# Row factors on VectorE, final scalings over three engines, and one run of squares for the last batch

## The diff under test

VectorE computes the second row factor itself, right after the reciprocal, and all final scalings become `y * rs + nmr`. The two small GpSimd products go. A table says which engine scales each chunk: two VectorE, one GpSimd, one ScalarE for the first twelve batches, then mostly GpSimd. GpSimd issues the affine of batch p + 3 ahead of the scaling of batch p. In the last batch ScalarE takes its four squares with a root after each pair and no scaling between them, and the factors are made by pairs.

```diff
+        scaled_by = ["VVPA"] * (B - 4) + ["VPPA", "VPPP", "VPPV", "VPVA"]
+        def finals(engine, p, chunks=C):
+            return sum(row.count(engine) for row in scaled_by[:p]) + scaled_by[p][:chunks].count(engine)
...
 (SyncE, store_rows)
-                sp.wait_ge(fin_done, FIN_DVE * (p + 1))
-                sp.wait_ge(fin_a, FIN_ACT * (p + 1))
+                for engine, done in (("V", fin_v), ("A", fin_a), ("P", fin_p)):
+                    if finals(engine, p):
+                        sp.wait_ge(done, finals(engine, p))
...
 (GpSimd)
-                nc.gpsimd.tensor_tensor(nm[q][:, :], s1[q][:, :], minus_share[:, :], ALU.mult).then_inc(nm_done, 1)
...
-                nc.gpsimd.tensor_tensor(nmr[q][:, :], nm[q][:, :], rs[q][:, :], ALU.mult).then_inc(nmr_done, 1)
...
+            def final(p):
+                q = p % 2
+                pool.wait_ge(nmr_done, p + 1)
+                for c in range(C):
+                    if scaled_by[p][c] == "P":
+                        y = slot(row_slot(p), c)
+                        nc.gpsimd.tensor_scalar(y, y, rs[q][:, c:c + 1], nmr[q][:, c:c + 1], ALU.mult, ALU.add).then_inc(fin_p, 1)
             pool.wait_ge(coef_done, 2)
-            for j in range(B):
-                if j + 2 < B:
-                    affine(j + 2)
-                negative_means(j)
-                if j:
-                    over_deviations(j - 1)
+            affine(2)
+            for p in range(B):
+                if p + 3 < B:
+                    affine(p + 3)
+                final(p)
...
 (ScalarE, rows_last)
                 for c in range(C):
-                    if c == 2:
-                        final(B - 2)
                     act.wait_ge(summed, C * (B - 1) + c + 1)
                     nc.scalar.activation(squares[c], ..., ACT.Square, ..., accum_out=ssq[1][:, c:c + 1])
-                    act.wait_ge(sq_done, C * (B - 1) + c + 1)
-                    nc.scalar.activation(sd[1][:, c:c + 1], ssq[1][:, c:c + 1], ACT.Sqrt, ...)
+                    if c % 2:
+                        act.wait_ge(sq_done, C * (B - 1) + c + 1)
+                        nc.scalar.activation(sd[1][:, c - 1:c + 1], ssq[1][:, c - 1:c + 1], ACT.Sqrt, ...)
...
 (VectorE)
             def final(p):
                 q = p % 2
-                dve.wait_ge(nm_done, p + 1)
                 dve.wait_ge(rs_done, p + 1)
-                for c in range(FIN_DVE):
-                    nc.vector.tensor_scalar(slot(row_slot(p), c), slot(row_slot(p), c), nm[q][:, c:c + 1], rs[q][:, c:c + 1],
-                                            ALU.add, ALU.mult).then_inc(fin_done, 1)
+                nc.vector.scalar_tensor_tensor(nmr[q][:, :], s1[q][:, :], -1.0 / H, rs[q][:, :], ALU.mult,
+                                               ALU.mult).then_inc(nmr_done, 1)
+                dve.wait_ge(nmr_done, p + 1)
+                for c in range(C):
+                    if scaled_by[p][c] == "V":
+                        y = slot(row_slot(p), c)
+                        nc.vector.tensor_scalar(y, y, rs[q][:, c:c + 1], nmr[q][:, c:c + 1], ALU.mult, ALU.add).then_inc(fin_v, 1)
...
+            final_last(0)    # reciprocal, nmr and the V chunk of chunks 0 and 1
+            final_last(1)    # the same for chunks 2 and 3
```

More of the change, by code:

```diff
@@ L108, in build @@
         eps = sb("eps", [P, 1])
-        minus_share = sb("minus_share", [P, C])
-        row_stats = sb("row_stats", [P, 6, 2, C])
-        s1, nm, ssq, sd, rs, nmr = ([row_stats[:, t, q] for q in range(2)] for t in range(6))
+        row_stats = sb("row_stats", [P, 5, 2, C])
+        s1, ssq, sd, rs, nmr = ([row_stats[:, t, q] for q in range(2)] for t in range(5))
         weight = xsum[:, 0:2 * E * B].rearrange("p (s e b) -> p s e b", s=2, e=E)
@@ L132, in build @@
         ident_set = sem("ident_set")
-        share_set = sem("share_set")
         table_loaded = sem("table_loaded")
@@ L151, in build @@
         summed = sem("summed")
-        nm_done, sq_done, sd_done, rs_done = sem("nm_done"), sem("sq_done"), sem("sd_done"), sem("rs_done")
-        nmr_done = sem("nmr_done")
-        fin_done, fin_a = sem("fin_done"), sem("fin_a")
+        sq_done, sd_done, rs_done, nmr_done = sem("sq_done"), sem("sd_done"), sem("rs_done"), sem("nmr_done")
+        fin_v, fin_a, fin_p = sem("fin_v"), sem("fin_a"), sem("fin_p")
         stored = sem("stored")
@@ L159, in build @@
         FIRST = 2
-        FIN_DVE = 3
-        FIN_ACT = C - FIN_DVE
         BY_CHUNK = 3
@@ L239, in _ @@
                 for c in range(C):
[L240 to L243, removed]
+                    engine = scaled_by[p][c]
+                    sp.wait_ge({"V": fin_v, "A": fin_a, "P": fin_p}[engine], finals(engine, p, c + 1))
                     sp.dma_start(out_by4[order[p], :, c * H:(c + 1) * H], slot(row_slot(p), c)).then_inc(stored, 16)
@@ L252, in _ @@
                                     pattern=[[-1, P]], channel_multiplier=1).then_inc(ident_set, 1)
-            nc.gpsimd.memset(minus_share[:, :], -1.0 / H).then_inc(share_set, 1)
             def load_w(i, first=False, last=False):
@@ L312, in affine @@
                                             ALU.mult, ALU.add).then_inc(aff_p, 1)
[L314 to L320, removed]
-                nc.gpsimd.tensor_tensor(nm[q][:, :], s1[q][:, :], minus_share[:, :], ALU.mult).then_inc(nm_done, 1)
[L323 to L328, removed]
-                nc.gpsimd.tensor_tensor(nmr[q][:, :], nm[q][:, :], rs[q][:, :], ALU.mult).then_inc(nmr_done, 1)
-            pool.wait_ge(share_set, 1)
-            pool.wait_ge(coef_done, 2)
-            for j in range(B):
-                if j + 2 < B:
-                    affine(j + 2)
-                negative_means(j)
-                if j:
-                    over_deviations(j - 1)
+            def final(p):
[5 more added lines that the diff above has]
+                        nc.gpsimd.tensor_scalar(y, y, rs[q][:, c:c + 1], nmr[q][:, c:c + 1], ALU.mult, ALU.add).then_inc(fin_p, 1)
+            pool.wait_ge(coef_done, 2)
+            affine(2)
[3 more added lines that the diff above has]
+                final(p)
         @block.scalar
@@ L444, in final @@
                 q = p % 2
[L445 to L449, removed]
+                act.wait_ge(nmr_done, B + 1 if p == B - 1 else p + 1)
+                for c in range(C):
+                    if scaled_by[p][c] == "A":
+                        y = slot(row_slot(p), c)
+                        nc.scalar.activation(y, y, ACT.Identity, bias=nmr[q][:, c:c + 1],
+                                             scale=rs[q][:, c:c + 1]).then_inc(fin_a, 1)
             def rows(p):
@@ L473, in rows_last @@
                                          scale=-float(H), accum_out=ssq[1][:, c:c + 1]).then_inc(sq_done, 1)
-                    act.wait_ge(sq_done, C * (B - 1) + c + 1)
-                    nc.scalar.activation(sd[1][:, c:c + 1], ssq[1][:, c:c + 1], ACT.Sqrt, bias=eps[:, 0:1],
-                                         scale=1.0 / H ** 3).then_inc(sd_done, 1)
+                    if c % 2:
+                        act.wait_ge(sq_done, C * (B - 1) + c + 1)
+                        nc.scalar.activation(sd[1][:, c - 1:c + 1], ssq[1][:, c - 1:c + 1], ACT.Sqrt, bias=eps[:, 0:1],
+                                             scale=1.0 / H ** 3).then_inc(sd_done, 1)
             act.wait_ge(coef_done, 1)
@@ L484, in _ @@
                 rows(p)
-                final(p - 1)
+                if "A" in scaled_by[p - 1]:
+                    final(p - 1)
             rows_last()
+            final(B - 1)
         @block.vector
@@ L738, in deviations @@
                 if p >= 2:
-                    dve.wait_ge(fin_a, FIN_ACT * (p - 1))
+                    dve.wait_ge(fin_a, finals("A", p - 2))
+                    dve.wait_ge(fin_p, finals("P", p - 2))
                 nc.vector.reciprocal(rs[q][:, :], sd[q][:, :]).then_inc(rs_done, 1)
@@ L743, in final, with final_last @@
                 q = p % 2
-                dve.wait_ge(nm_done, p + 1)
                 dve.wait_ge(rs_done, p + 1)
-                for c in range(FIN_DVE):
-                    nc.vector.tensor_scalar(slot(row_slot(p), c), slot(row_slot(p), c), nm[q][:, c:c + 1], rs[q][:, c:c + 1],
-                                            ALU.add, ALU.mult).then_inc(fin_done, 1)
+                nc.vector.scalar_tensor_tensor(nmr[q][:, :], s1[q][:, :], -1.0 / H, rs[q][:, :], ALU.mult,
+                                               ALU.mult).then_inc(nmr_done, 1)
+                dve.wait_ge(nmr_done, p + 1)
+                for c in range(C):
+                    if scaled_by[p][c] == "V":
+                        y = slot(row_slot(p), c)
+                        nc.vector.tensor_scalar(y, y, rs[q][:, c:c + 1], nmr[q][:, c:c + 1], ALU.mult, ALU.add).then_inc(fin_v, 1)
+            def final_last(h):
+                cs = slice(2 * h, 2 * h + 2)
+                dve.wait_ge(sd_done, B + h)
+                if not h:
```

(13 more changed lines are left out.)

## The computation

```python
scores = x.mean(axis=1) @ router_w + router_b
top1 = jnp.argmax(scores, axis=-1)
out = jnp.einsum('bnm,bmk->bnk', adj, jnp.einsum('bnh,bhk->bnk', x, expert_w[top1]))
# mean, var: over all rows of the batches that share an expert
y = (out - mean[top1]) * rsqrt(var[top1] + 1e-5) * gamma[top1] + beta[top1]
r = x + relu(y)
result = (r - r.mean(-1)) / jnp.sqrt(r.var(-1) + 1e-5)
```

## The kernel as it stood

| | before |
|---|---|
| median of 3 runs | 444.38 us (444.37 to 445.52) |
| profiled execution | 443.74 us, span 441.9 us |
| PE, DVE busy | 401.8 us, 356.6 us |
| ACT, POOL busy | 236.3 us, 126.8 us |
| HBM read, written | 68.18 MB, 16.78 MB |

### Its profile

One profiled execution on the slowest core, in us unless ns is written; L12 is line 12 of the kernel. 1 busy time (PEld: TensorE's weight loads), 2 busy tenths in 40 slices (PEclk: granted clock), 3 DMA queues, 4 the chain that ended last, 5 costly groups with the idle time before them and its releaser, 6 DMA issues.

```text
span 441.9 us, 6736 instructions
## 1 busy us (share of the span) xinstructions
PE 401.8 (91%) x1912; PEld 336.4 (76%) x1912; DVE 356.6 (81%) x827; ACT 236.3 (53%) x481; POOL 126.8 (29%) x160
## 2 busy tenths in 40 slices
PE   8999999999999999999999999999999997555640
PEld 8887888888888888888888888888888886445630
DVE  3788697878787878787878787878788489999995
ACT  5536254545454545454545454545452406899995
POOL 0040524040404040404040403030300005999960
PEclk9999999999999999999999999999999999989785
DMA  7920743525252525252525252525252754899998
GB/s 296 362 105 1 268 162 142 190 96 190 95 190 95 190 95 190 95 190 95 190 95 190 95 190 95 190 95 190 95 190 95 274 213 188 295 415 426 425 420 292
DMA packets 13260, 85.09 MB, mean 193 GB/s; under 512 B 1600, under 2 KB 1600, under 8 KB 3392
## 3 DMA queue, kind: packets, MB, share of 16 engines
q1 hardware_dynamic: 10944, 68.18, 40.6%
q0 software_dynamic: 2304, 16.78, 10.7%
HBM read 68.18 MB, written 16.78 MB: 192 GB/s over the span
## 4 chain that ended last, share of the span: by engine, by line
PE 79%; DVE 15%; issue 2%; DMA 2%; ACT 1%; DVEq 0%; POOLq 0%; POOL 0%; SPq 0%
PE bank L769 27%; PE bank L771 26%; PE bank L770 26%; DVE arena L732 7%; DVE arena L747 5%; DMA arena<-adj_t_dram 2%; DVE alo L497 1%; DVE arena L673 1%; PE bank L776 0%; DVE xlo L497 0%; ACT router_rows L472 0%; DVE row_stats L740 0%; PE bank L900 0%; ACT arena L448 0%; DVE bn_parts L585 0%
## 5 line engine op out<-in xcount | busy, mean ns | idle before, releaser
L769 PE MATMUL bank<-ahi,xhi 128*128 128x512 f32 x256 | 101.5, 396 | 0.5 <-DVE alo L497 0.5
L771 PE MATMUL bank<-ahi,xlo 128*128 128x512 f32 x256 | 99.9, 390 | 0.0
L770 PE MATMUL bank<-alo,xhi 128*128 128x512 f32 x256 | 99.7, 389 | 0.0
L769 PE MATMUL bank<-thi,whi 128*128 128x512 f32 x240 | 93.6, 390 | 0.0
L771 PE MATMUL bank<-thi,wlo 128*128 128x512 f32 x240 | 93.5, 389 | 0.0
L770 PE MATMUL bank<-tlo,whi 128*128 128x512 f32 x240 | 93.4, 389 | 0.0
L263 POOL DMA_DIRECT2D arena<-w_dram x16 | 9.2, 576 | 265.0 <-issue 265.0
L377 ACT ACTIVATE thi<-bank 128x512 fp32r<-128x512 f32 x64 | 37.7, 596 | 79.3 <-PE bank L771 78.8
L536 DVE TENSOR_TENSOR tlo<-bank,thi 128x512 fp32r<-128x512 f32 x64 | 43.5, 687 | 29.4 <-ACT thi L377 29.4
L497 DVE TENSOR_TENSOR xlo<-arena,xhi 128x512 fp32r<-128x512 f32 x64 | 42.4, 718 | 27.9 <-ACT xhi L346 22.8
L366 ACT ACTIVATE whi<-arena 128x512 fp32r<-128x512 f32 x60 | 32.9, 620 | 56.7 <-DMA arena<-w_dram 56.7
(11 more groups left out here) (96 smaller groups left out, 537.7 us busy)
## 6 DMA issues: line engine op xcount, KB each, us to landing
arena<-x_dram SPq DMA_DIRECT2D x32, 1024.0 KB, 4.8
arena<-w_dram POOLq DMA_DIRECT2D x16, 1024.0 KB, 5.1
arena<-adj_t_dram SPq DMA_DIRECT2D x15, 1024.0 KB, 4.8
out_dram<-arena SPq DMA_DIRECT2D x13, 1024.0 KB, 8.3
out_dram<-arena SPq DMA_DIRECT2D x12, 256.0 KB, 3.4
router_rows<-router_dram SPq DMA_DIRECT2D x1, 1026.0 KB, 11.8
arena<-adj_t_dram SPq DMA_DIRECT2D x2, 512.0 KB, 7.1
gamma_beta<-gamma_beta_dram SPq DMA_DIRECT2D x1, 16.0 KB, 8.4
```

Of the source, the lines that this page charges most:

```text
L769: nc.tensor.matmul(dst, shi, mhi, start=start, stop=False)
L770: nc.tensor.matmul(dst, shi, mlo, start=False, stop=False)
L771: return nc.tensor.matmul(dst, slo, mhi, start=False, stop=stop)
```

## On the chip

The edit hardly moved the run time (+0.15%).

| | before | after |
|---|---|---|
| median of 20 runs | 444.68 us (443.82 to 445.60) | 445.38 us (445.22 to 445.70) |
| ratio | | 1.0015, 95% interval 1.0009 to 1.0022 |
| profiled execution, span | 443.74 us, 441.9 us | 445.28 us, 443.6 us |
| affine of one batch to the next, mean of ten | 4.05 us | 4.31 us |
| VectorE has ended its sums and turns to batch 12 (before: first scaling; after: the product) | 425.38 us | 427.65 us |

The change made the kernel slower by 0.7 us. The forecast was 442.9 us, faster; the measured time lies inside the stated range, near its slow end. The profiled execution of before is one of its quicker ones (443.74 us against a median of 444.68 us), so the two spans differ by more than the medians, 1.7 us.

A forecast was written before the change was run, and what follows sets the result against it. The prediction took VectorE, ScalarE, GpSimd and the DMA engines as full, with room only at the end: 444.38 us less 1.5 us of regained DMA time, no loss on GpSimd, gives 442.9 us, range 441.3 to 445.6 us.

The forecast's parts named there:

- VectorE, ScalarE, GpSimd and the DMA engines are all full in the middle: Last stage, from 371 us: all full, DMA share 1.03, so freeing VectorE mid-stage buys nothing by itself.
- GpSimd's five passes of a batch: GpSimd, twelve batches: four affines and one added scaling at 0.75 us each, 3.76 us before the surplus.
- the surplus: GpSimd's batch: 0.43 us from VectorE's scalings beside it; two thirds, 0.29 us, stay as three scalings become two.
- the two small products: Taken from GpSimd in each batch: 0.38 + 0.28 = 0.66 us saved there.
- The strongest way to the other side: GpSimd's passes stay at 0.86 us or slow, last affine 2.4 us later, about 446 us; slower by over 0.3%: 0.15.
- the class within 0.3%: Whole kernel: measured time within 0.3% of before, chance 0.33; faster by more had 0.52, slower by more 0.15.
- The last chunk is ready about 2.3 us sooner: Kernel's end: ScalarE loses scalings of batches 13 and 14 and two roots, VectorE two last-batch scalings; 2.3 us sooner.
- 1.5 us of unused DMA time: From 430 us on: of 2.05 us unused DMA time, about 1.5 us come back before stores meet the DMA rate.

The follow-up runs named there:

- the first kernel: Batches 0 to 11 as in the kernel before the change, batches 12 to 15 and the end as in the changed kernel; 444.47 us, ratio to before 0.9991.

## Afterwards

### Why the prediction was wrong

**The main cause.** The change lengthened the period of the middle batches (from the affine of one batch to that of the next) from 4.05 us on average (3.94 us where nothing fell out of step) to 4.31 us, some 2.6 us over ten batches. The shorter end took only part of that back, and the kernel became 0.7 us slower (445.38 against 444.68 us). With the new middle and the old end the time was 446.59 us against 444.63 us of before, 2.0 us slower. The period is that long because VectorE's product (the second row factor, 128x4 elements) and its scalings on one side and GpSimd's passes (each one instruction over a chunk of 128x512) on the other make each other wait.

VectorE works almost without a break in all these kernels, and its sums and the reciprocal take 2.50 to 2.51 us a batch in each. The rest of its batch moves with what GpSimd runs beside it (us, start to start, one batch without disturbance from each trace):

| kernel | product | scalings | period |
|---|---|---|---|
| before | none | 1.43 (three) | 3.94 |
| after the change | 0.50 | 1.31 (two) | 4.31 |
| after, product left out | none | 1.58 (two) | 4.08 |
| after, GpSimd's scaling left out | 0.19 | 1.31 (two) | 4.00 |
| after, that scaling given to VectorE | 0.19 | 2.22 (three) | 4.91 |

Product, scalings and the 2.50 us make the period. Undisturbed, the product needs 0.19 us and a scaling 0.46 us, which would make a batch of VectorE 2.50 + 0.19 + 0.92 = 3.61 us after the change (an estimate from the traces); GpSimd's five bare passes are 3.76 us. So 0.5 us and more of the 4.31 us are waits.

**Step by step.**

- *VectorE, ScalarE, GpSimd and the DMA engines are all full in the middle.* Right by the trace (VectorE and GpSimd 5.00 of 5 us, ScalarE 4.97, DMA share 1.03 at 400 to 405 us), and it should have been a warning: what moves from one full engine to another must be priced with its waits.
- *GpSimd's five passes of a batch take 0.75 us each, and two thirds of the surplus that VectorE's scalings had added: 3.76 + 0.29 = 4.05 us against 4.10 us, no loss.* This step failed. The five bare passes are 3.76 us. The surplus was mis-sized: instead of 0.29 us it was 0.17 us in the four affines (3.17 to 3.18 against 3.01 us) and 0.29 us in the scaling (1.04 against 0.75 us), 0.46 us, and 0.1 us of waiting for the factor comes on top: 4.31 us. The step also summed GpSimd's passes alone, while VectorE's stream was as full and grew as well.
- *The term that was left out is VectorE's product of the factor.* The prediction counted the two small products as taken from GpSimd and never priced the one put on VectorE. It stood in the sum at nothing. The product took 0.47 us a batch in the middle, against 0.16 us where no GpSimd pass ran: it ended only when GpSimd's pass did (423.81 and 423.80 us). With the product left out, the period was 4.08 us and the time 442.89 us: the prediction's 4.05 us and 442.9 us, for a kernel without it. That kernel lacks the product in the last batches too, and its other engines wait for the reciprocal instead, 0.7 us earlier in the batch, so not all of the 2.5 us is the product's in the middle, and the agreement of the time is in part luck.
- *The strongest way to the other side, that GpSimd's passes stay at 0.86 us and the last affine comes 2.4 us later.* Its sizes are what came: four affines of 3.17 us and a scaling of 1.04 us make 4.21 us, 0.84 us a pass, with 0.1 us of waiting for the factor, and the last affine ended at 428.1 us instead of 425.7 us. That GpSimd alone then sets the period is not what the trace shows: the chain of waits stays on VectorE, whose product and scalings the passes hold up. Its time, 446 us, was 0.6 us too high. The measured change, 0.15%, lies in the class within 0.3%, which had a chance of 0.33, and the measured time inside the range of 441.3 to 445.6 us; the direction and the reason forecast were wrong.
- *The last chunk is ready about 2.3 us sooner, since ScalarE and VectorE have less to do at the end.* Right in kind, but smaller: from VectorE's turn to batch 12 (425.38 us before, 427.65 us after) to the last scaling it took 12.6 us before and 10.8 us after, 1.7 us less. Since that turn came 2.3 us later, the last chunk was 0.55 us late. The last batch had collisions too: its two half products, of 128x2 elements, took 0.54 and 0.46 us beside GpSimd's scalings.
- *With the chunks sooner, 1.5 us of unused DMA time come back.* The reverse. From 425 us to the end the DMA engines left 4.0 us unused (shares of 0.54, 0.83 and 0.90 over 5, 5 and 8.6 us), where before it were 2.2 us (0.97, 0.87 and 0.80 over 5, 5 and 7 us); the 1.8 us between them are about the 1.7 us by which the span grew. They stood nearly idle at 425 us and at 429 to 431 us, waiting for the last chunks of batches 11 and 12 to be scaled (425.52 and 430.01 us). The chunks behind them came closer together, and the span ran 5.1 us past the last scaling (443.6 and 438.49 us) instead of 4.0 us.

**One cause or two.** Both moves cost. With GpSimd's scaling in the middle left out the period was 4.00 us and the time 442.37 us; with the product left out, 4.08 us and 442.89 us. The first of these also frees the product of GpSimd's pass (0.15 us instead of 0.47 us), so the two shares are not to be added up. But giving the scaling back to VectorE while the product stayed there did not restore the kernel before: the period went to 4.91 us and the time to 452.77 us, since GpSimd waits for the factor ahead of its next affines, and they then start together with VectorE's three scalings, which take 2.30 us instead of 1.51 us. What a piece costs depends on what runs beside it.

The Trainium skill, page "SBUF — State Buffer", section "SBUF: two separate sides", states that VectorE and GpSimd share a pair of SBUF ports as "an **exclusive lock**, not a bandwidth split": a VectorE instruction in a two-port mode, or with two SBUF inputs against a GpSimd one that reads SBUF, waits for the whole of a GpSimd instruction that started first. The traces agree for the product: with two SBUF inputs, it ended with a GpSimd pass in the middle batches (0.47 us) and took 0.16 us without one, and the sums, which have one input in PSUM, kept their 0.67 us in every kernel. In the other direction each VectorE scaling, 0.46 us alone, lengthened GpSimd's stream by 0.17 to 0.23 us only; which part of an instruction holds the other engine up is not shown by these runs.

**What stays open.** Two kernels with the old middle and the new end took 444.47 us and 444.10 us, ratios 0.9991 (0.9978 to 1.0005) and 0.9992 (0.9982 to 1.0002): whether the new end alone makes the old kernel faster is not settled. By the traces it shortens the way from VectorE's turn to batch 13 to the last scaling from 8.6 to 7.4 us. The runs of the first kernel fell into two groups (443.2 to 443.9 us and 445.0 to 445.6 us), of which only the second was traced. The old middle falls out of step in some batches, two times in the profiled execution of before, and three and four times in those of these two kernels. What sets that off was not tried; it may be why the times of before spread over 1.8 us and those of after over 0.5 us.

### What to carry to other kernels

Before moving small or large work between VectorE and GpSimd, look in the timeline at what the other engine runs at that moment: a product of two SBUF tiles cost its own length and what was left of GpSimd's pass, so 128x4 elements came to half a microsecond a batch, while a reciprocal of the same size kept its 0.17 us. Where both are full, take the price of a piece from a row in which the other engine runs the same thing beside it; a scaling on VectorE cost 0.46 us in one place and 0.91 us in another. And a table of who does what cannot be judged apart from the order of the waits: the same chunk given back to its old owner cost 7.4 us more, since one wait lined the two engines up.

### What the runs showed of the hardware

- A VectorE scaling of 128x512 lasts about 0.55 us where it is alone, with the next instruction 0.46 to 0.48 us behind its start, and up to 1.06 us beside GpSimd's passes. Each one lengthens GpSimd's four passes, 3.01 us alone, by 0.17 to 0.23 us: 3.18 us with two scalings of which one falls on the fifth pass (0.93 instead of 0.75 us), 3.46 us with two, 3.63 us with three. Which engine loses more depends on the order: with two scalings begun just ahead of GpSimd's passes VectorE lost 0.38 us and GpSimd 0.45 us; with the two begun inside the passes VectorE lost 0.64 us and GpSimd 0.35 us.
- A VectorE product of two SBUF tiles of 128x4 took 0.15 to 0.16 us alone and 0.47 to 0.68 us behind a GpSimd pass; the reciprocal of one tile of 128x4 took 0.17 us in both places.
- The kernel that locked the two engines into one pattern was slower but steadier, 445.22 to 445.70 us against 443.82 to 445.60 us.
